# Row maxima of the first attention turned by VectorE and sent in twelve pieces by the sync queue, and waits between the first layer's scatters

**Profile.** How to read it: one execution, slowest core, us unless ns; L and a number is a source line. 1 busy time by engine, 2 the same in 40 slices (tenths; PEclk the granted TensorE clock), 3 DMA queues, 4 the chain that set the end, 5 groups by cost and what they waited for, 6 DMA issues and landing times. The chain is left out here.

```text
span 1942.3 us, 35946 instructions
## 1 busy us (share of the span) xinstructions
PE 1706.8 (88%) x12191; PEld 1180.7 (61%) x12221; DVE 1327.7 (68%) x4195; ACT 942.2 (49%) x2227; POOL 789.4 (41%) x957
## 2 busy tenths in 40 slices
PE   6888888989988898998796787688999999988898
PEld 2444444647756777777684555455777777766445
DVE  7888773634466788877747888864576676666546
ACT  2666664213424777776544555323444444443352
POOL 3333320176746566663525454211133323433450
PEclk7999999999998999999898999789999999999998
DMA  4344420239853444342214543009000000030867
GB/s 111 94 128 101 92 68 27 69 123 349 312 140 77 86 90 93 81 87 63 75 34 101 153 117 90 17 3 339 19 22 34 33 8 4 13 98 1 265 207 306
DMA packets 180437, 200.41 MB, mean 103 GB/s; under 512 B 86500, under 2 KB 150129, under 8 KB 176928
## 3 DMA queue, kind: packets, MB, share of 16 engines
q1 hardware_dynamic: 161920, 155.92, 29.5%
q0 software_dynamic: 15168, 41.54, 6.0%
q10 hardware_dynamic: 3168, 0.66, 0.2%
HBM read 131.88 MB, written 75.44 MB: 107 GB/s over the span
## 5 line engine op out<-in xcount | busy, mean ns | idle before, releaser
L539 DVE TENSOR_REDUCE sbuf<-psum 128x2 f32<-128x512 f32 x256 | 164.9, 685 | 36.5 <-PE psum L352 35.5
L190 POOL TENSOR_TENSOR sbuf<-sbuf 128x1 f32<-128x1 f32 x128 | 73.2, 574 | 272.9 <-DVE sbuf L182 272.8
L2013 ACT ACTIVATE sbuf<-psum 128x512 f32<-128x512 f32 x256 | 138.3, 593 | 74.1 <-PE psum L1764 72.5
L3829 ACT ACTIVATE sbuf<-psum,sbuf 128x128 f32<-128x128 f32 x256 | 113.6, 455 | 88.9 <-DVE sbuf L3641 88.8
L681 ACT ACTIVATE sbuf<-psum 128x1024 f32<-128x1024 f32 x128 | 130.4, 1020 | 38.0 <-PE psum L374 30.4
L3921 POOL DMA_INDIRECT l_slot_inputs<-sbuf x96 | 97.1, 1011 | 98.4 <-DVE sbuf L3712 73.4
L3466 PE MATMUL psum<-sbuf 128*128 128x256 f32 x512 | 123.2, 384 | 4.9 <-DVE sbuf L3659 4.9
L3392 PE MATMUL psum<-sbuf 128*128 128x256 f32 x512 | 116.4, 381 | 0.8 <-ACT sbuf L3793 0.8
L352 PE MATMUL psum<-sbuf 112*128 112x256 bf16 x512 | 104.4, 289 | 14.2 <-DVE sbuf L539 7.2
L1889 DVE CUSTOM_DVE_ANT_0 sbuf<-psum,sbuf 128x128 f32<-128x128 f32 x512 | 112.5, 284 | 0.8 <-PE psum L1743 0.8
L3392 PEld LDWEIGHTS psum<-sbuf 128*128 128x128 f32 x512 | 96.7, 191 | 20.7 <-issue 9.0
(11 more groups left out here) (436 smaller groups left out, 4481.7 us busy)
## 6 DMA issues: line engine op xcount, KB each, us to landing
l_pair_outputs<-sbuf SPq DMA_DIRECT2D x24, 512.0 KB, 6.9
sbuf<-in_l_gu_pairs SPq DMA_DIRECT2D x32, 384.0 KB, 7.6
sbuf<-l_pair_outputs SPq DMA_DIRECT2D x16, 768.0 KB, 15.4
sbuf<-l_q_parts SPq DMA_DIRECT2D x16, 384.0 KB
l_q_parts<-sbuf SPq DMA_DIRECT2D x64, 96.0 KB, 2.2
sbuf<-l_q_parts SPq DMA_DIRECT2D x32, 192.0 KB
l_k_parts<-sbuf SPq DMA_DIRECT2D x64, 96.0 KB, 2.2
sbuf<-l_k_parts SPq DMA_DIRECT2D x32, 192.0 KB
```

Source lines behind the costliest of these rows:

```text
L539: dve.tensor_reduce(top3[:, 2 * hp:2 * hp + 2, c], score_bank[v % 2].rearrange("p (j t) -> p j t", j=2), AXX, ALU.max, negate=True).then_i ...
L2013: act.activation(e_t[i % 4][:, h * BANK:(h + 1) * BANK], turn_bank[:, h * BANK:(h + 1) * BANK], ACT.Exp).then_inc(*exped.up())
L3829: last = act.activation(e_t[u % 3][:, j * P:(j + 1) * P], score_bank[:, j * P:(j + 1) * P], ACT.Exp, bias=mt[:, j:j + 1], scale=rq[:, lo + ...
```

**Old kernel.**

| what | value |
| --- | --- |
| time, median of 3 runs | 1948.42 us (1941.8 to 1955.2) |
| profiled execution's own time | 1943.57 us |
| its span | 1942.3 us |
| TensorE (PE) busy | 1706.8 us, 88% |
| VectorE (DVE) busy | 1327.7 us, 68% |
| ScalarE (ACT) busy | 942.2 us, 49% |
| GpSimd (POOL) busy | 789.4 us, 41% |
| mean granted TensorE clock | 0.953 of full |

**Computes.**

```python
def layer0_attention(x, ctx):                      # x, ctx: (C=128, T=256) of one batch element
    xn = layernorm(x)
    q = rope(heads(Wq @ xn + bq, 16)); k = rope(heads(Wk @ ctx + bk, 4)); v = heads(Wv @ ctx + bv, 4)
    for h in range(16):
        p = softmax(q[h].T @ k[h // 4] / sqrt(8))  # (256 queries, 256 keys)
        o[h] = p @ v[h // 4]
    return x + tanh(g) * (Wo @ o + bo)
```

**Change tried.** VectorE turns the 128x32 maxima in four blocks of 32x32 ahead of the split. The split parts then hold, on partition 32c + r, the 32 queries of block c for head and half r. The sync queue writes each of the three parts as four pieces (one for each block c, 32 stretches of 64 bytes) straight into the stack's row. TensorE's transposition, ScalarE's copy and its three issues are gone, and so are the waits on them. In the feed-forward block GpSimd waits, ahead of every fourth scatter but the first, until one more of the shared expert's first products is done.

```diff
     def pe_keys(b):
         if b >= 3:
-            pe.wait_ge(*top_kept.at(b - 1))
+            pe.wait_ge(*q_read.at(b + 1))
...
-    def pe_turn_top(b):
-        pe.wait_ge(*top_split.at(b + 1))
...
-        pe.transpose(pro_bank.bitcast(BF16)[0:96, 0:P], top_part[b % 2], m.ident_bf).then_inc(*top_turned.up())
...
     def pe_shifted_scores(u):
         b, g, kc = u // 8, u // 2 % 4, u % 2
         if u % 8 == 0:
-            pe.wait_ge(*top_in[b % 3].at(48 * (b // 3 + 1)))
+            pe.wait_ge(*top_in[b % 3].at(192 * (b // 3 + 1)))
...
     def dve_split_top(b):
-        top, chain = top_t[b % 2], m.chain
+        chain = m.chain
         hi, mid, lo = (top_part[b % 2][:, 32 * i:32 * i + 32] for i in range(3))
         dve.wait_ge(*maxed.at(16 * b + 16))
+        dve.transpose(top_full, top_t[b % 2]).then_inc(*chain.up())
+        dve.wait_ge(*chain.now())
         if b >= 2:
-            dve.wait_ge(*top_turned.at(b - 1))
-        dve.tensor_copy(hi, top).then_inc(*chain.up())
+            dve.wait_ge(*top_in[(b - 2) % 3].at(192 * ((b - 2) // 3 + 1)))
+        dve.tensor_copy(hi, top_full).then_inc(*chain.up())
...
-    def act_send_top(b):
-        act.wait_ge(*top_turned.at(b + 1))
...
-        act.activation(top_row[b % 2], pro_bank.bitcast(BF16)[0:96, 0:P], ACT.Copy).then_inc(*top_kept.up())
-        act.wait_ge(*top_kept.at(b + 1))
-        for i in range(3):
-            act.dma_start(q_stack[b % 3][STACK + 48 + i:STACK + 49 + i, :], top_row[b % 2][32 * i:32 * i + 32, :]).then_inc(*top_in[b % 3].up(16))
...
+    def sp_send_top(b):
+        sp.wait_ge(*top_split.at(b + 1))
+        for i in range(3):
+            row = q_stack[b % 3][STACK + 48 + i:STACK + 49 + i, :].rearrange("i (h c t) -> i h c t", h=2 * H0, c=4)
+            for c in range(4):
+                sp.dma_start(row[:, :, c, :], split_cols(top_part[b % 2], 3)[32 * c:32 * c + 32, i]).then_inc(*top_in[b % 3].up(16))
...
         sp_load_context(3)
+        sp_send_top(0)
         for b in range(NB - 3):
...
                 ffn.sp_clear(b - 3)
+            sp_send_top(b + 1)
             sp_store_queries(b + 3)
             sp_store_keys(b + 3)
             sp_load_stacks(b + 3)
+        for b in (NB - 2, NB - 1):
+            sp_send_top(b)
...
             for b in range(NB):
+                if b % 4 == 0 and (k or b):
+                    pool.wait_ge(*upped.at(LATE - 7 + 4 * k + b // 4))
                 pool_scatter(b, k)
```

More of the change, by code:

```diff
@@ L249, in l0_attention @@
     top_t = [mem.f32(2 * H0) for _ in range(2)]
-    top_rest = mem.f32(2 * H0)
-    top_part = [mem.bf16(3 * 2 * H0) for _ in range(2)]
-    top_row = [mem.bf16(P, 96) for _ in range(2)]
+    top_full, top_rest = mem.f32(32), mem.f32(32)
+    top_part = [mem.bf16(3 * 32) for _ in range(2)]
     av_t = [mem.f32(BANK) for _ in range(2)]
@@ L282, in l0_attention @@
     scored, maxed, shifted, exped = (m.mark(s) for s in ("scored", "maxed", "diff_turned", "exped"))
-    top_split, top_turned, top_kept = m.mark("sums_ready"), m.mark("sums_turned"), m.mark("xt_kept")
+    top_split = m.mark("sums_ready")
     valued, av_kept, av_turned, av_read = m.mark("valued"), m.mark("av_scaled"), m.mark("av_summed"), m.mark("av_read")
@@ L428, in pe_program @@
             pe_scores(v)
-            if v == 16:
-                pe_turn_top(0)
         for u in range(LAST):
@@ L451, in pe_program @@
                     pe_project(b - 1)
-            if i == 4 and b + 1 < NB:
-                pe_turn_top(b + 1)
             if b + 3 < NB:
@@ L541, in dve_split_top @@
     def dve_split_top(b):
-        top, chain = top_t[b % 2], m.chain
+        chain = m.chain
         hi, mid, lo = (top_part[b % 2][:, 32 * i:32 * i + 32] for i in range(3))
         dve.wait_ge(*maxed.at(16 * b + 16))
+        dve.transpose(top_full, top_t[b % 2]).then_inc(*chain.up())
+        dve.wait_ge(*chain.now())
         if b >= 2:
-            dve.wait_ge(*top_turned.at(b - 1))
-        dve.tensor_copy(hi, top).then_inc(*chain.up())
+            dve.wait_ge(*top_in[(b - 2) % 3].at(192 * ((b - 2) // 3 + 1)))
+        dve.tensor_copy(hi, top_full).then_inc(*chain.up())
         dve.wait_ge(*chain.now())
-        dve.tensor_tensor(top_rest, top, hi, ALU.subtract).then_inc(*chain.up())
+        dve.tensor_tensor(top_rest, top_full, hi, ALU.subtract).then_inc(*chain.up())
         dve.wait_ge(*chain.now())
@@ L665, in act_keys_mid @@
         act.activation(kpart[b % 2][:, 1], rope_room(b)[3][0:32], ACT.Copy).then_inc(*k_mid.up())
-    def act_send_top(b):
-        act.wait_ge(*top_turned.at(b + 1))
-        if b >= 2:
-            act.wait_ge(*top_in[(b - 2) % 3].at(48 * ((b - 2) // 3 + 1)))
-        act.activation(top_row[b % 2], pro_bank.bitcast(BF16)[0:96, 0:P], ACT.Copy).then_inc(*top_kept.up())
-        act.wait_ge(*top_kept.at(b + 1))
-        for i in range(3):
-            act.dma_start(q_stack[b % 3][STACK + 48 + i:STACK + 49 + i, :], top_row[b % 2][32 * i:32 * i + 32, :]).then_inc(*top_in[b % 3].up(16))
     def act_exp(u):
@@ L714, in act_program @@
             act_keys_mid(b)
-        act_send_top(0)
         act.wait_ge(*cleared.now())
@@ L730, in act_program @@
                     act_projected(b - 1)
-            if i == 4 and b + 1 < NB:
-                act_send_top(b + 1)
             if b + 3 < NB:
```

**Predicted.** In the first attention TensorE and VectorE take turns, both mostly busy. Adding 2 us (steady batches), 2 us (first), 2 us (last) and 0.5 us (scatters) gave 6.5 us, 1948.4 to about 1955 us; predicted 1954 us, range 1942 to 1974 us.

**Outcome.** Run time went up by 1.7%.

| | before | after |
| --- | --- | --- |
| time, median of 10 runs each | 1942.58 us | 1977.98 us (1974.74 to 1984.3) |
| ratio | | 1.0173, 95% interval 1.0153 to 1.0193 |
| span of the profiled execution | 1942.3 us | 1980.7 us |
| mean granted TensorE clock | 0.953 | 0.945 |

The change makes the kernel 1.7% slower, about 35 us; it lies outside the range that was forecast. All of it arises in the first attention: its first scores start 1.8 us earlier after the change (24.4 against 26.2 us; the loads at the start came in a little sooner in that execution), its last shifted scores start at 356.2 us instead of 316.2 us, 40.0 us later.

A forecast was written before the change was run, and what follows sets the result against it.

The forecast's parts named there:

- Start and size: Whole kernel: 6.5 us slower, from 1948.4 us to about 1955 us; 0.81 chance of staying within 1%.
- What is removed and VectorE's turn nearly cancel, with up to 0.4 us a batch to gain on ScalarE's copy: First attention: TensorE's 0.66 us wait for ScalarE's copy goes, gaining up to 0.4 us; VectorE's turn adds about 0.2 us.
- Room of 8.4 us between the split and the shifted scores: First attention, old order: shifted scores need the row maxima at 200.10 us, 8.4 us after the split has ended.
- 0.5 us an issue, the last piece in place after 7.7 us; 0.6 us, after 8.8 us, as the worse case: Sync queue, twelve pieces: 7.7 us falls just inside 8.4 us; 8.8 us costs some 0.4 us a batch.
- 2 us in all for the steady batches: First attention: the twelve steady batches together lose 2 us.
- 2 us for the first batch and 2 us for the last: First attention: the first and last batches have less room and lose 2 us each.
- 0.5 us for the waits between the scatters: Feed-forward block, GpSimd: four scatters after the last awaited product end near 430.5 us, 0.5 us later.
- The way to the other side, 0.86 us an issue and about 2000 us: First attention: maxima land 11.7 us after the split, 15 batches lose 3.3 us each; slower by over 1% had chance 0.15.

**Why the prediction was wrong.**

The main cause: the sync queue needs 0.62 us to issue each of the twelve pieces, 7.5 us in a row, so TensorE can start on them only 8.9 to 9.8 us after VectorE has split them, and where it does not have to wait it would start after 7.65 us. TensorE waited 35.8 us for them in the profiled execution. With the same twelve pieces spread over two queues it waited 2.8 us and the kernel took 1941.3 us, beside 1943.05 us of the kernel before. The idle wait then costs a second time within the attention: in 7 of the 11 steady batches the granted clock fell from 1.00 to half, in five of them before the wait was over and in two up to 1.1 us after it.

Point by point:

- *Start and size.* The forecast added about 6 us to 1948.4 us, the median of three runs; ten runs gave 1942.58 us. The changed kernel took 35 us more than that.
- *What is removed and VectorE's turn nearly cancel, with up to 0.4 us a batch to gain on ScalarE's copy.* Right in direction. Where the maxima aren't late (all twelve pieces over two queues, or only eight of them sent), a batch takes 17.32 us instead of 17.55 us. The wait for that copy, 0.66 us in the batch that the forecast was read from, was only 0.39 us in an ordinary one. VectorE's turn took 0.21 us (0.2 us forecast).
- *Room of 8.4 us between the split and the shifted scores.* Too large. It was read from one of the longer batches; in an ordinary batch of the old order it was 8.15 us. And the change itself shortens it: with ScalarE's copy no longer late, TensorE gets to the shifted scores after 7.65 us. A saving ahead of the deadline had to be taken from the room, and wasn't.
- *0.5 us an issue, the last piece in place after 7.7 us; 0.6 us, after 8.8 us, as the worse case.* This is the step that failed. The price was drawn between a context load on the same queue (0.42 us) and a piece on ScalarE's queue (0.60 us), although the latter was the nearer in form: both move 32 stretches between partitions. It was 0.62 us. Over the eleven issues that the forecast counted ahead of the last piece, 0.12 us too little is 1.3 us, more than the margin of 0.7 us; 9.0 us instead of 7.7 us agrees with the 8.9 us of the shortest batches. The longer ones, up to 9.8 us, come on top.
- *2 us in all for the steady batches.* Mis-sized through the two steps above, and through one that was not in the sum. By the lengths of the batches: 18.61 us where the clock stays full, so 1.06 us lost to the delay in each of eleven, 12 us; and about 2.0 us more in each of seven, where it falls, 14 us. Against the 24.7 us measured in the eleven the two terms come out 1 us too high, since a few batches of before were longer than 17.55 us, up to 18.1 us.
- *The clock.* Not in the prediction at all. In the kernel before it was 1.00 in all steady batches. The changed kernel has an idle wait of 1.3 to 2.2 us for the maxima in each steady batch, full clock ahead of it, and after seven of them products at half rate (in one batch 2.85 us where 1.92 us is usual). The Trainium skill says in "TensorE: Matmul & The Clock Gate", Part 1, "What's actually happening", that "the default state is throttled, and activity releases the throttle"; the trace agrees in kind. With the wait filled with products, the clock was 1.00 in every steady batch and none took over 19.8 us. That kernel took 1972.90 us, beside 1973.58 us without the fill in the same series of runs, so the clock's share of the 35 us stays open.
- *2 us for the first batch and 2 us for the last.* Too small. The two batches between the first three splits took 7.3 us more; the two between the last three 5.1 us more, and what follows the last split 4.7 us more. There the longest waits lie, 4.56 us in the first batch and 6.09 us in the last, where less other work stands between the split and the need.
- *0.5 us for the waits between the scatters.* The last scatter starts 1.4 us later relative to the first: the forecast looked at the last of the waits alone, and earlier ones add to it (0.35 us ahead of the fifth scatter, 0.55 us ahead of the ninth). In the time it can't be seen: with these waits alone the kernel took 1943.03 us, beside 1943.26 us (ratio 0.9977 to 1.0032).
- *The way to the other side, 0.86 us an issue and about 2000 us.* The mechanism is the one that came, at 0.62 us an issue, and with the clock's falls, which this way did not have either.

**What to carry to other kernels.**

A transfer cut into n pieces on one queue arrives about n issue times and one landing after the first issue begins, here 12 x 0.62 + 1.8 = 9.2 us where 8.9 to 9.8 us were measured. Take the issue time of the most similar transfer in the trace, and compare the sum with the room that is left after the change's own savings are taken off it. If a margin is smaller than n times the doubt in one issue, the case is open and the range has to say so. The Trainium skill holds in "DMA: Bandwidth & Descriptors", section "Issuing engines are not separate DMA queues", that starting transfers on several engines saves only the time it takes to initiate them, usually small beside the transfer. The runs agree with the first half: over two queues the landing stayed at 1.8 to 1.9 us. But for pieces of 2 KB the issue was a third of the landing, 0.62 us, and twelve came in a row: spreading them won the whole 35 us back. And a wait put on TensorE inside a dense stage can make it run slower afterwards: look at the granted clock of the stretches on either side of it.

**What the runs showed of the hardware.**

- The fall of the clock does not follow the length of the single wait. In the changed kernel the batch with a wait of 1.91 us (ended at 63.90 us) kept a clock of 1.00, and so did that with 1.70 us (at 163.09 us); those with 1.79 us (at 182.14 us) and with only 1.36 us (at 202.15 us) had 0.92. The same attention, in the kernel without the waits between the scatters, had five such batches where this had eight. What picks them wasn't settled. In each steady batch TensorE also waits about 1.7 us for VectorE; with only eight pieces sent, or with all twelve over two queues, only this wait is left in most batches, and the clock stayed 1.00 in all of the steady ones.
- The time of an issue hardly follows the bytes: a piece of 2 KB in 32 stretches took the sync queue 0.62 us and ScalarE's queue 0.65 us (2.60 us for four); the old piece of 8 KB in 32 stretches took 0.60 us.
